# Attention and channel mixing on eight cores: one pace for the woven work, jobs that run into the next quarter, first keys between input rows, and the token difference on VectorE

## The chip, the cores and the metric

The kernel runs on one Trainium2 chip, the same program on its 8 cores, each with one sequence of the batch and no exchange between them. The metric is the device time in microseconds of the slowest core. TensorE is called PE here, VectorE DVE, ScalarE ACT, GpSimd POOL and SyncE SP, as in the profile.

## What is computed

For each of 8 sequences of 2048 tokens by 1024 channels: an attention layer (its own layer norm, 16 heads of 64, rotary positions, a bilinear matrix per head on the keys), a layer norm of the sum with the input, then a channel-mixing feed-forward that uses each token and the one ahead of it, and a layer norm again. Cut from the reference:

```python
xn = (x - mu) / jnp.sqrt(var + LN_EPS) * gamma
q, k, v = xn @ Wq, xn @ Wk, xn @ Wv            # to heads
q = apply_rotary(q, cos, sin) * DHEAD ** (-0.5)
k = apply_rotary(k, cos, sin)
kt = jnp.einsum('bhnd,hde->bhne', k, W_bilinear)
attn = jax.nn.softmax(jnp.einsum('bhid,bhjd->bhij', q, kt), axis=-1)
attention = (attn @ v) @ Wo
x = _layernorm(x + attention)
x_prev = jnp.concatenate([zeros, x[:, :-1, :]], axis=1)
xr = mu_r * x + (1.0 - mu_r) * x_prev
xk = mu_k * x + (1.0 - mu_k) * x_prev
out = sigmoid(xr @ W_r.T) * (square(relu(xk @ W_k.T)) @ W_v.T)
x = _layernorm(x + out)
```

## The kernel before, in words

Each engine has a program written by hand, and waits on semaphores. What is done in which order comes from one list of jobs, made by `_make_plan` (line 84): START (all ahead of attention), DURING (woven into attention) and AFTER (behind it). Every engine walks through the same lists and does its part of each job in order.

Attention is 512 units: 32 blocks (4 quarters of 512 query tokens, 8 pairs of heads in each) of 16 units of 128 keys. A unit is, on PE, the scores into psA or psB (`qk`), later the product with the values into psO (`pv`) and the sums of the exponentials into psL (`sums`); on ACT it is one exponential of 128x1024 (line 738), whose bias comes from CVEC. CVEC holds a bound of each block's scores: `sq` squares queries or keys, `n` (one slot of PE) sums the squares into a PSUM bank and DVE takes their maximum into NRM, `nd` sends them through DRAM to all partitions, and `ch` makes the constants: two products on DVE (PRD), then a power and a scaling on POOL. Constants of blocks 0 to 7 come from `ch` 0 to 3, those of the second quarter's blocks 8 to 15 from `ch` 4, and so on. ACT waits for them ahead of the first exponential of a block, lines 733 and 734.

PE takes units in groups of four, and the other work between them. A clock of its own, `now` in units, says when a job may go on: each of its slots (a matmul of 512 columns) moves `now` by 1/`_rate(job)`, "gap" moves it without work, "until" sets it. With a rate of 3 a unit has three slots; a transpose job ("t") has rate 1.0. ACT, DVE and POOL do their part of a job in the group of two units (`GROUP`, `AT_GROUP`) in which its last slot falls. In groups without other work PE has only the units themselves. The other work writes to two PSUM banks in turn (psF, psG), START and AFTER to more.

Jobs: "ln1" layer norm of 512 input rows, "x" transposes of one channel tile of them, "v" values of 128 tokens, "e" and "o" the even and odd halves of a query or key item (DVE multiplies with the tables into TROT, POOL combines to EO, for queries SP copies EO to QT), "b" the bilinear product of a key item. Quarter one (units 0 to 127) carries the second half of the values and the query items 20 to 31. Each later quarter carries the rest of the layer for the quarter of tokens ahead of it: "wo" output projection, "ln2", "t" transposes of a channel tile with the token difference and both mixes, "k" keys of the feed-forward, "r" and "w" gate and output, "ln3". The last quarter's is done in AFTER.

At the end of each block DVE does `release` (line 963: copy psO to OST, copy the sums, reciprocal) and `spread` (line 973: eight copies of 32x256 into RSP), and POOL does `scale` (line 640), the product into QT. For block 31 DVE does that product itself (line 1001). In "t" ACT copies the transposed tile to YTB (line 708), DVE keeps the last column in PRV, POOL subtracts neighbouring columns into TMIX (line 620), and DVE's `mix` makes XK and XR from TMIX and YTB (line 958). In "w" DVE makes GV from the gate (a tanh on ACT, line 728) and adds to Y (lines 936, 942); `second_residual` takes the statistics of the tile of the job ahead (line 766), POOL makes the factors (`deviation`, lines 527 to 533), and ACT or DVE normalises (lines 672, 781).

```python
            def exponentials(u):
                blk = u // NTC
                if u % NTC == 0:
                    s.wait_ge(e_cv, blk // 2 + 1 if blk < NPR else NQD + blk // NPR)
```

## Time and profile before

| | us |
|---|---|
| median of the 3 runs shown | 989.37 |
| lowest and highest of them | 979.63, 1015.49 |
| the profiled execution | 977.45 |
| its span, slowest core (core 4) | 975.9 |
| spans of the eight cores | 966.8 to 975.9 |

All rows below are of core 4 in the profiled execution, whose times start at the span's start. Busy times of PE are those of matmuls that overlap in a pipeline, so starts of successive ones tell its pace, not their durations. A unit's number is the number of its exponential on ACT: exponential 0 starts at 167.8 us, 32 at 221.9, 128 at 367.7, 140 at 379.8, 268 at 548.2, 396 at 718.5, and the last at 876.0.

### The profile page before, as it was taken

How to read it: one execution, taken by the hardware profiler on the slowest of the kernel's cores; microseconds unless marked ns; L12 is line 12 of the kernel's file. 1: busy time of each engine (PE TensorE's matmuls, PEld its weight loads, DVE VectorE, ACT ScalarE, POOL GpSimd, SP SyncE). 2: the span in 40 equal slices, each digit the busy share in tenths (PEclk: the TensorE clock that was granted, in tenths of full speed). 3: DMA queues.
4: the chain of work that ended last, by engine and by line, in shares of the span. 5: the costliest groups of instructions: out<-in, count | busy, mean ns of one | idle time of the engine just before them, and what ended most of it. 6: DMA issues, size and time to landing. Idle time of an engine off the chain costs nothing.

```text
span 975.9 us, 20114 instructions; the slowest of 8 cores (966.8 to 975.9 us)
## 1 busy us (share of the span) xinstructions
PE 835.7 (86%) x6183; PEld 337.7 (35%) x6272; DVE 536.2 (55%) x1006; ACT 652.4 (67%) x695; POOL 296.0 (30%) x383
## 2 busy tenths in 40 slices
...
GB/s 203 256 220 69 33 35 15 11 2 3 29 82 66 33 15 143 117 48 10 78 57 64 164 115 39 7 81 50 82 151 111 86 5 170 46 129 172 2 1 87
DMA packets 24907, 75.33 MB, mean 77 GB/s; under 512 B 5352, under 2 KB 10856, under 8 KB 20072
## 3 DMA queue, kind: packets, MB, share of 16 engines
...
q8 instruction: 58, 0.95, 0.4%
q14 instruction: 41, 0.34, 0.1%
...
## 4 chain that ended last, share of the span: by engine, by line
PE 61%; issue 13%; DVE 10%; ACT 8%; POOL 4%; DMA 2%; SPq 1%; another core or an unknown queue 1%; DVEq 0%; POOLq 0%; ACTq 0%
PE psO L1241 10%; ACT PB L738 6%; PE psA L1218 6%; PE psL L1251 6%; PE psB L1218 5%; PE psG L1176 4%; PE psF L1188 4%; PE psG L1115 3%; PE psF L1065 2%; PE psF L1115 2%; PE psG L1065 2%; PE psF L1097 2%; DVE BNS L766 2%; PE psF L1165 2%; DVE XR L958 2%
## 5 line engine op out<-in xcount | busy, mean ns | idle before, releaser
L738 ACT ACTIVATE PB<-psA,CVEC 128x1024 bf16<-128x1024 f32 x256 | 285.7, 1116 | 144.1 <-PE psA L1218 139.6
L738 ACT ACTIVATE PB<-psB,CVEC 128x1024 bf16<-128x1024 f32 x256 | 284.2, 1110 | 0.0
L1241 PE MATMUL psO<-PB,VT 128*64 128x512 bf16 x1024 | 142.9, 396 | 2.2 <-DVE OST L968 1.4
L1218 PE MATMUL psB<-QT,KTT 64*128 64x512 bf16 x512 | 101.9, 390 | 28.4 <-ACT PB L738 27.8
L642 POOL TENSOR_TENSOR QT<-OST,RSP 128x512 bf16<-128x512 f32 x31 | 43.0, 1388 | 238.4 <-DVE RSP L979 225.5
L1218 PE MATMUL psA<-QT,KTT 64*128 64x512 bf16 x512 | 102.6, 397 | 11.7 <-ACT PB L738 8.9
L571 POOL TENSOR_TENSOR EO<-TROT,TROT 128x512 bf16<-128x512 f32 x64 | 79.9, 1269 | 104.0 <-DVE TROT L836 89.4
L1251 PE MATMUL psL<-PB,ONES 128*32 128x256 bf16 x2048 | 83.6, 280 | 0.0
L979 DVE COPY RSP<-RCP 32x256 f32<-32x256 f32 x256 | 75.3, 294 | 8.3
L1241 PEld LDWEIGHTS psO<-PB,VT 128*64 128x64 bf16 x1024 | 48.0, 110 | 65.4 <-issue 43.7
L527 POOL TENSOR_SCALAR RS<-MV 128x1 f32<-128x1 f32 x48 | 16.6, 345 | 163.1 <-DVE MV L776 162.8
L1251 PEld LDWEIGHTS psL<-PB,ONES 128*32 128x32 bf16 x2048 | 41.9, 96 | 61.6 <-issue 60.9
L1218 PEld LDWEIGHTS psA<-QT,KTT 64*128 64x128 bf16 x512 | 25.1, 93 | 107.0 <-issue 107.0
L971 DVE RECIPROCAL RCP<-RCP 128x256 f32<-128x256 f32 x32 | 56.1, 1752 | 3.3
L606 POOL TENSOR_TENSOR QT<-TMIX 128x512 bf16<-128x512 f32 x32 | 33.1, 1041 | 62.9 <-DVE TMIX L927 62.9
L968 DVE COPY OST<-psO 128x512 f32<-128x512 f32 x32 | 22.0, 686 | 53.4 <-PE psL L1251 53.4
L620 POOL TENSOR_TENSOR TMIX<-YTB 128x512 f32<-128x512 f32 x32 | 37.8, 1193 | 41.5 <-DVE YTB L912 21.4
L1176 PE MATMUL psG<-WF,XR 128*128 128x512 bf16 x176 | 47.5, 380 | 2.5 <-issue 2.1
L1218 PEld LDWEIGHTS psB<-QT,KTT 64*128 64x128 bf16 x512 | 29.5, 94 | 55.6 <-issue 48.2
L936 DVE SCALAR_TENSOR_TENSOR GV<-GATE,psF 128x512 f32<-128x512 f32 x24 | 16.1, 672 | 57.4 <-ACT GATE L728 27.8
L766 DVE BATCH_NORM_STATS2 BNS<-Y 128x6 f32<-128x512 f32 x64 | 44.1, 689 | 5.0 <-DVE Y L894 4.3
L1188 PE MATMUL psF<-WF,QT 128*128 128x512 bf16 x183 | 46.4, 380 | 0.3 <-issue 0.3
...
## 6 DMA issues: line engine op xcount, KB each, us to landing
...
```

The lines of the kernel that those rows point to most:

```text
L571: g.tensor_tensor(out=EO[it % 2][x][:], in0=tr[2 * x][:], in1=tr[2 * x + 1][:], op=op).then_inc(c_po, 1)
L642: g.tensor_tensor(out=cs(QT, blk % NPR, blk // NPR), in0=OST[:], in1=RSP[:], op=ALU.mult).then_inc(f_ntt, 1)
L738: s.activation(out=PB[u % (2 * NPV)][:], in_=SBANK[u % 2][:], func=AF.Exp, scale=f32(0.125), bias=CVEC[:, blk:blk + 1]).then_inc(f_exp, 1)
L766: v.bn_stats(out=BNS[b][:, 6 * h:6 * h + 6], in_=src).then_inc(l_st, 1)
L971: v.reciprocal(out=RCP[:], in_=RCP[:]).then_inc(f_rc, 1)
L979: v.tensor_copy(out=RSP[r:r + 32, c0:c0 + 256], in_=RCP[32 * q:32 * q + 32, :]).then_inc(f_sp, 1)
L1115: ins = t.matmul(out, wt[:, lo:lo + 128], cs(XBF, cc, nt), start=(cc == 0), stop=(cc == NCH - 1))
L1176: ins = t.matmul(out, XR[:, lo:lo + 128], wf[:, 512 * cc:512 * cc + 512], start=(cc == 0), stop=(cc == NCH - 1))
L1188: ins = t.matmul(out, QT[:, lo:lo + 128], wf[:, 512 * cc:512 * cc + 512], start=(cc == 0), stop=(cc == NCH - 1))
L1218: ins = t.matmul(SBANK[u % 2][:, 512 * hh:512 * hh + 512], KTT[64 * hh:64 * hh + 64, 2048 * pr + 128 * kc:2048 * pr + 128 * kc + 128], QT[ ...
L1241: t.matmul(PSO[64 * hh:64 * hh + 64, :], VT[:, lo:lo + 64], PB[u % (2 * NPV)][:, 512 * hh:512 * hh + 512], start=(kc == 0), stop=(kc == NT ...
L1251: ins = t.matmul(PSL[32 * q:32 * q + 32, 0:256], ONES32[:], PB[u % (2 * NPV)][:, 256 * q:256 * q + 256], start=(kc == 0), stop=(kc == NTC ...
```

## The change

It has six parts.

1. *Pace.* `_rate` gives 2.55 slots a unit to the projections and norms of quarter one, 2.6 to the work of the next two quarters and 2.95 to that of the third (3.0 before). The jobs of quarter one end at unit 127.8 (108.7 before), the blocks of the first two feed-forward quarters at 267 and 395 (254 and 382), so over the start of the next quarter; the next starts at 139, 267.25 and 395 (140, 268 and 396). Norm 5 comes at 128.8 and `ch` 4 in group 130 (before: 110.7 and group 110); `sq` 6 and 7, norms 6 and 7, `ch` 5 and `nd` 6 move from units 116 to 122 in among the output projections of the second quarter (145 to 158). New square tiles SQL take those squares, as the residual tiles XRES lie over SQ, and SP loads residuals after norm 5.
2. *Start.* Key items 0 and 1 and the product of item 0 stand ahead of the transposes of input rows 3, items 2 to 4 among the values. Input tiles 12 to 15 lie elsewhere, so item 0 needs not wait for them; the first table is asked for once tile 7 has landed, and the first key weights ahead of the tiles of rows 3.
3. *Difference.* DVE's `mix` subtracts into TMIX; POOL's part of "t" goes.
4. *Last release.* ACT copies psO to OST and does four of the eight copies into RSP, the other two pairs stay on DVE.
5. *Last quarter's statistics.* DVE takes the statistics of a tile right behind its own sum.
6. *Last normalisations.* ACT does those of tiles 0 and 1 behind the tanh of tiles 2 and 3, and those of 2 and 3 in "ln3".

```diff
@@ _make_plan @@
+    start += [("ln1", 0)] + rows(0) + [("ln1", 1)] + values(0) + rows(1)
+    start += [("ln1", 2)] + values(1) + rows(2) + [("ln1", 3)]
+    start += item(0) + item(1) + [("b", 0)] + rows(3) + values(2)
+    start += item(2) + [("b", 1)] + values(3) + item(3) + [("b", 2)] + item(4) + [("b", 3)]
...
-    first += [("gap", 2.0), ("n", "q", 5), ("ch", NQD), ("nd", NQD + 1),
-              ("gap", 6.0), ("sq", "q", 6), ("gap", 2.0), ("n", "q", 6), ("sq", "q", 7),
-              ("gap", 2.0), ("n", "q", 7), ("ch", NQD + 1), ("nd", NQD + 2), ("ffn",)]
+    first += [("gap", 1.0), ("n", "q", 5), ("ch", NQD), ("nd", NQD + 1), ("ffn",)]
...
+        if j == 0:
+            jobs[6:6] = [("n", "q", 7), ("ch", NQD + 1), ("nd", NQD + 2)]
+            jobs[4:4] = [("n", "q", 6), ("sq", "q", 7)]
+            jobs[2:2] = [("sq", "q", 6)]
...
-        first += [("until", 128.0 * (j + 1) + 12.0)] + ffn(j, 1)
+        first += [("until", 128.0 * (j + 1) + 11.0)] + ffn(j, 1)
@@ _rate @@
-    return 3.0 if job[0] in ("v", "e", "o", "n") else 3.0
+    if job[0] in ("v", "e", "o", "n"):
+        return 2.55
+    return 2.6 if job[1] < NNT - 2 else 2.95
@@ sync_program @@
-            y.wait_ge(s_x[15], 16)
             for nt in range(NNT):
+                y.wait_ge(s_x[15 if nt else 7], 16)
                 y.dma_start(out=TAB[nt][:], in_=tab_h[nt]).then_inc(s_tab[nt], 16)
...
-                    y.wait_ge(e_nm, INDEX[("n", "q", 7)] + 1)
+                    y.wait_ge(e_nm, INDEX[("n", "q", 5)] + 1)
@@ pool_program @@
                         load_x(2)
+                        load_wk(0)
                         load_x(3)
-                    elif nt == 1:
-                        g.wait_ge(s_x[15], 16)
-                        load_wk(0)
...
-                elif kind == "t":
...
-                    g.tensor_tensor(out=TMIX[i % 2][:], in0=yt[:, 1:513], in1=yt[:, 0:512],
-                                    op=ALU.subtract).then_inc(t_m1, 1)
@@ act_program @@
-                elif kind == "w" and job[1] == NNT - 1 and job[2] == 1 and job[3] > 0:
-                    normalise(16 + 8 * job[1] + 4 + job[3] - 1, job[3] - 1)
                 elif kind == "ln3" and job[1] == NNT - 1:
+                    normalise(16 + 8 * job[1] + 6, 2)
                     normalise(16 + 8 * job[1] + 7, 3)
...
+                    _, j, h, tt = job
+                    if j == NNT - 1 and h == 1 and tt >= 2:
+                        normalise(16 + 8 * j + 4 + tt - 2, tt - 2)
...
+            s.wait_ge(f_pv, NU)
+            s.wait_ge(f_ntt, NBLK - 1)
+            s.copy(out=OST[:], in_=PSO[:]).then_inc(f_oc, 1)
+            s.wait_ge(f_rc, NBLK)
+            for q in range(2, 4):
+                for r in (64, 96):
+                    s.copy(out=RSP[r:r + 32, 256 * (q - 2):256 * (q - 2) + 256],
+                           in_=RCP[32 * q:32 * q + 32, :]).then_inc(f_sp, 1)
@@ dve_program @@
-                    if i % 8 > 0:
+                    if i % 8 > 0 and j < NNT - 1:
                         second_residual(j, i - 1)
...
+                    if j == NNT - 1:
+                        second_residual(j, i)
...
+                v.tensor_tensor(out=TMIX[i % 2][:], in0=yt[:, 1:513], in1=yt[:, 0:512],
+                                op=ALU.subtract).then_inc(t_m1, 1)
                 v.wait_ge(t_m1, i + 1)
...
-                v.tensor_copy(out=OST[:], in_=PSO[:]).then_inc(f_oc, 1)
+                if blk < NBLK - 1:
+                    v.tensor_copy(out=OST[:], in_=PSO[:]).then_inc(f_oc, 1)
...
-                for q in range(4):
+                for q in range(4 if blk < NBLK - 1 else 2):
```

Where DVE stands at the end of quarter one. NRM is a norm's maximum, PRD the products of `ch`, TROT an item's multiplications, OST, RCP and RSP the release and spread of a block. Before:

```order
L845 TENSOR_TENSOR SQ_92<-QT 128x512
L845 TENSOR_TENSOR SQ_93<-QT 128x512
L836 TENSOR_TENSOR TROT_83<-psG,TAB_77 128x512
L836 TENSOR_TENSOR TROT_84<-psG,TAB_77 128x512
L857 TENSOR_REDUCE NRM<-psF 128x1
L875 TENSOR_TENSOR PRD<-KMX,NRB 128x4 x2
L968 COPY OST<-psO 128x512
L969 COPY RCP<-psL 128x256
L971 RECIPROCAL RCP<-RCP 128x256
L979 COPY RSP<-RCP 32x256 x8
L845 TENSOR_TENSOR SQ_90<-QT 128x512
```

After:

```order
L855 TENSOR_TENSOR SQ_92<-QT 128x512
L855 TENSOR_TENSOR SQ_93<-QT 128x512
L846 TENSOR_TENSOR TROT_83<-psG,TAB_77 128x512
L846 TENSOR_TENSOR TROT_84<-psG,TAB_77 128x512
L867 TENSOR_REDUCE NRM<-psF 128x1
L987 COPY OST<-psO 128x512
L988 COPY RCP<-psL 128x256
L990 RECIPROCAL RCP<-RCP 128x256
L885 TENSOR_TENSOR PRD<-KMX,NRB 128x4 x2
L998 COPY RSP<-RCP 32x256 x8
L904 TENSOR_TENSOR Y<-psG,XRES_123 128x512
```

`ch` 4 (PRD) stood ahead of the release of block 6, behind the maximum of norm 4; now it stands behind the maximum of norm 5 and behind the release of block 7. Line 857 is 867 now, 875 is 885, and 968, 969, 971 and 979 are 987, 988, 990 and 998.

ACT at the very end: GATE is the tanh, Y the normalisation. Before, and then after:

```order
L728 ACTIVATE GATE_115<-psF 128x512
L728 ACTIVATE GATE_116<-psA 128x512
L672 ACTIVATE Y<-Y,NM_157,RS_153 128x1024
L728 ACTIVATE GATE_115<-psB 128x512
L672 ACTIVATE Y<-Y,NM_158,RS_154 128x1024
L728 ACTIVATE GATE_116<-psO 128x512
L672 ACTIVATE Y<-Y,NM_159,RS_155 128x1024
L672 ACTIVATE Y<-Y,NM_160,RS_156 128x1024
```

```order
L728 ACTIVATE GATE_119<-psF 128x512
L728 ACTIVATE GATE_120<-psA 128x512
L728 ACTIVATE GATE_119<-psB 128x512
L673 ACTIVATE Y<-Y,NM_161,RS_157 128x1024
L728 ACTIVATE GATE_120<-psO 128x512
L673 ACTIVATE Y<-Y,NM_162,RS_158 128x1024
L673 ACTIVATE Y<-Y,NM_163,RS_159 128x1024
L673 ACTIVATE Y<-Y,NM_164,RS_160 128x1024
```

The tanh of tile 2 stood behind the normalisation of tile 0, that of tile 3 (the last) behind that of tile 1. Now tile 2's has none ahead of it, and the last stands behind tile 0's.

PE before attention: MATMUL psX<-IDF,XTL are the transposes of "x", <-XBF,WK the key halves, <-EO,WBB the product. After:

```order
L1103 MATMUL psG<-IDF,XTL_66 128x128
L1135 MATMUL psA<-XBF,WK_72 128x512 x16
L1135 MATMUL psB<-XBF,WK_72 128x512 x16
L1147 MATMUL psO<-EO_86,WBB_98 128x512
L1147 MATMUL psL<-EO_86,WBB_98 128x512
L1147 MATMUL psO<-EO_87,WBB_99 128x512
L1147 MATMUL psL<-EO_87,WBB_99 128x512
L1103 MATMUL psF<-IDF,XTL_67 128x128
L1103 MATMUL psF<-IDF,XTL_68 128x128
L1103 MATMUL psF<-IDF,XTL_69 128x128
L1103 MATMUL psF<-IDF,XTL_70 128x128
```

Before, the transposes of rows 3 (XTL_67 to XTL_70, eight tiles) and four value jobs on each side of them stood ahead of the first key half; now 32 slots of keys and the first product stand ahead of these transposes.

## Rows read from the trace of the kernel before

**Rows 1.** The page, part 1: busy us (share of the span) xinstructions of each engine.

```profile
PE 835.7 (86%) x6183; PEld 337.7 (35%) x6272; DVE 536.2 (55%) x1006; ACT 652.4 (67%) x695; POOL 296.0 (30%) x383
```

**Rows 2.** Windows: stretch, length, busy (count) of PE, PEld, DVE, ACT, POOL; PEclk, DMA, GB/s.

```profile
167.80:367.70 199.90, 173.82 (x1333) 61.75 (x1352) 91.73 (x184) 138.98 (x136) 47.47 (x43) 0.91 0.14 30
367.70:379.90 12.20, 9.59 (x96) 3.00 (x96) 5.05 (x11) 12.20 (x14) 1.80 (x2) 1.00 0.77 179
379.90:548.10 168.20, 151.31 (x1294) 58.83 (x1312) 96.92 (x186) 141.76 (x145) 46.71 (x58) 1.00 0.34 73
...
718.40:877.20 158.80, 145.74 (x1204) 56.47 (x1220) 89.29 (x171) 129.84 (x133) 41.56 (x53) 0.98 0.45 95
```

**Rows 3.** Timeline of PE, a dense group; start us, us, engine, line, work.

```profile
254.89 0.39 PE L1218 MATMUL psA<-QT,KTT 64*128 64x512 bf16 x2
...
260.31 0.39 PE L1218 MATMUL psA<-QT,KTT 64*128 64x512 bf16 x2
```

**Rows 4.** Timeline of PE, two jobs of eight matmuls at the end.

```profile
957.74 1.89 PE L1176 MATMUL psO<-WF,XR 128*128 128x512 bf16 x8
959.47 1.89 PE L1188 MATMUL psL<-WL,QT 128*128 128x512 bf16 x8
```

**Rows 5.** Timeline of PE, waits at norm jobs; [idle before <-releaser].

```profile
296.07 0.59 PE L1115 MATMUL psG<-XBF,WQ 128*128 128x512 bf16 x1 [2.88 <-DVE TROT L826]
...
356.03 0.62 PE L1137 MATMUL psG<-SQ,ONES 128*32 128x512 bf16 x4 [5.15 <-DVE SQ L845]
```

**Rows 6.** Timelines of PE, DVE and POOL: norm, release, maximum, constants.

```profile
360.81 0.40 PE L1137 MATMUL psF<-SQ,ONES 128*32 128x512 bf16 x4
...
347.88 0.69 DVE L968 COPY OST<-psO 128x512 f32<-128x512 f32 x1 [3.33 <-PE psL L1251]
...
349.00 1.75 DVE L971 RECIPROCAL RCP<-RCP 128x256 f32<-128x256 f32 x1
...
361.33 0.69 DVE L857 TENSOR_REDUCE NRM<-psF 128x1 f32<-128x512 f32 x1 [2.46 <-PE psF L1137]
...
364.13 0.24 POOL L586 TENSOR_SCALAR CVEC<-PRD 128x8 f32<-128x8 f32 x1 [0.16 <-POOL PRD L583]
```

**Rows 7.** Timelines of DVE and POOL, two channel tiles of the last mixing.

```profile
909.17 0.74 DVE L958 SCALAR_TENSOR_TENSOR XK<-TMIX,MUKC,YTB 128x512 bf16<-128x512 f32 x1
909.83 1.52 DVE L958 SCALAR_TENSOR_TENSOR XR<-TMIX,MURC,YTB 128x512 bf16<-128x512 f32 x1
...
911.40 0.74 DVE L958 SCALAR_TENSOR_TENSOR XK<-TMIX,MUKC,YTB 128x512 bf16<-128x512 f32 x1
...
909.45 1.35 POOL L620 TENSOR_TENSOR TMIX<-YTB 128x512 f32<-128x512 f32 x1 [1.54 <-DVE YTB L912]
```

**Rows 8.** Timeline of DVE, release of the last block.

```profile
880.12 0.68 DVE L968 COPY OST<-psO 128x512 f32<-128x512 f32 x1
...
883.10 2.62 DVE L979 COPY RSP<-RCP 32x256 f32<-32x256 f32 x8
885.82 0.69 DVE L1001 TENSOR_TENSOR QT<-OST,RSP 128x512 bf16<-128x512 f32 x1
```

**Rows 9.** Timelines of PE, DVE and POOL around input rows 3.

```profile
55.22 3.40 PE L1097 MATMUL psA<-WVB,XBF 128*128 128x512 bf16 x15 [0.25 <-ACT XBF L685]
...
65.28 0.30 PE L1083 MATMUL psO<-IDF,XTL 128*128 128x128 f32 x1 [1.31 <-ACT XTL L680]
...
60.62 1.28 DVE L766 BATCH_NORM_STATS2 BNS<-XTL 128x6 f32<-128x512 f32 x2
...
82.60 2.50 POOL L571 TENSOR_TENSOR EO<-TROT,TROT 128x512 bf16<-128x512 f32 x2 [18.80 <-DVE TROT L836]
```

**Rows 10.** Timelines of ACT and DVE, the last tile.

```profile
964.90 0.58 ACT L728 ACTIVATE GATE<-psO 128x512 f32<-128x512 f32 x1
...
970.77 1.24 ACT L672 ACTIVATE Y<-Y,NM,RS 128x1024 f32<-128x1024 f32 x1 [0.29 <-POOL NM L533]
...
967.24 0.67 DVE L942 SCALAR_TENSOR_TENSOR Y<-GV,Y 128x512 f32<-128x512 f32 x1
```

57 lines of the change are left out of this document (26 added, 31 removed).

## The prediction

> **What bounds the kernel now.** I read the cores first (all between 966.8 and 975.9 us, so the page's core stands for all), then the busy shares [rows 1], then the 512 exponentials of attention, one a unit, as a clock of their own: how long a stretch of units takes [rows 2]. TensorE is busy 86%, ScalarE 67%, and the reader is to see that attention lasts from 167.8 to 877.2, 709.4 of 975.9 us, and has two paces. Where other work is woven in, a group of four units with twelve slots takes 260.31 - 254.89 = 5.42 us [rows 3]; a slot is 1.73/8 = 0.216 us (two jobs of eight matmuls start at 957.74 and 959.47 [rows 4]). So four units cost 5.42 - 12 x 0.216 = 2.83 us of TensorE by themselves, 0.71 a unit, and 1.36 with three slots. Where nothing is woven in, TensorE would need 0.71, but ScalarE needs 1.01 a unit (twelve exponentials fill the 12.2 us from 367.7 [rows 2]). Each such sparse unit throws away 0.30 us of TensorE. Then I set each stretch against that ideal. Units 0 to 127 take 199.9 us; 109 dense and 19 sparse ones would be 148.2 + 19.2 = 167.4, so 32.5 us are waits and half clock: the granted clock is 0.91 there, 1.00 and 0.98 in the later rows. There a unit is 168.2/128 = 1.31 us on average, here 1.56.
>
> **Pace and gaps.** Ideal times, dense units x pace + sparse x 1.01; the 16 units with transposes of each later quarter keep their rate and are left out on both sides.
> Quarter one: 328 slots of projections and twelve or so of norms. Before, 109 x 1.36 + 31 x 1.01 = 179.5 us to unit 140. After, at 2.55 slots a unit costs 0.71 + 0.55 = 1.26: 128 x 1.26 + 11 x 1.01 = 172.4 us to unit 139. Gain 7.1.
> First feed-forward quarter: 256 slots in 85.3 units and 26.7 sparse ones are 143.0 us. After, at 2.6 a unit costs 1.27, with two norm jobs: 99.3 x 1.27 + 13 x 1.01 = 139.2. Gain 3.8. Second: 143.0 to 138.5, gain 4.5. Third, rate 2.95 and one unit more: 130.8 to 131.2, loss 0.4. Together 15.0 us. Bounds 8 (if the short gaps served ScalarE's copies, and TensorE now waits there) and 16.
>
> **Waits in quarter one.** They sit at the norm jobs. A one-slot job between two of eight leaves the two PSUM banks no time to be read, so TensorE waits 2.88 us for DVE; a square that stands behind a reciprocal costs 5.15 us; and the matmuls behind such a wait take 0.62 in place of 0.40 us, which is the lower clock level, 1.2 GHz [rows 5, 6]. The second kind goes: the squares of the last two norms move to units 145 and 150, and stand seven units ahead of their sums. The first kind stays at five places, of 1 to 2 us each; norm 2 still meets a release (of block 5, where it met that of block 4) and keeps near 2 us and some half clock. I take 13 of the 32.5 us as left, bounds 6 and 30. Two norm jobs in the second quarter cost 1.5.
>
> **A new wait at unit 128.** The constants of blocks 8 to 15 now come from a `ch` job in group 130, while ScalarE's exponential 128 waits for them (line 734). Queued behind it are all later exponentials, and TensorE's scores of unit 130 wait for it. Ahead of the constants on DVE stand the norm's maximum and the whole release of block 7. From the norm's matmul to the maximum 0.5 us; maximum, product, POOL's root and scaling 364.37 - 361.33 = 3.0; release, now between them, 350.75 - 347.88 = 2.9 [rows 6]. Exponential 127 ends about when the values of its group may start, and those, the sums and the norm take 2.2 us. Together 8.6 us, in a stretch that ScalarE bounds, so no slack hides it; with 1.4 us of half clock behind it, 10 us. Bounds 6 and 14. So of the waits of quarter one 32.5 - 13 - 10 = 9.5 us are gained.
>
> **The difference on DVE.** Today POOL takes it in 1.35 us and DVE's two mixes follow. The mix that meets POOL's work takes 1.52 us, the other 0.74, and a channel tile 911.40 - 909.17 = 2.23 [rows 7]. On DVE a tile is two tiny copies, 0.13, the difference 0.69 (as the product of 128x512 in [rows 8]) plus 0.17 for the wait on itself, and two mixes 0.655 apart: 2.30 us. That is the same: +0.3 us over eight tiles in the tail; in each of the three quarters in attention the first tile comes 1.35 - 0.69 = 0.7 us sooner, an estimate. Bounds over the kernel -3 and +12, the latter with mixes that stay as slow as the mean of the two rows.
> By the Trainium skill (SBUF — State Buffer, "Who interferes with whom") a DVE instruction with two SBUF inputs and a GpSimd instruction that reads SBUF hold one port pair in turn, and the later one waits to the end of the other. The trace agrees, with 1.52 against 0.74. By that rule both mixes fall to 0.74; without it, at the mean of 1.13, a tile would be 3.1 us and the tail 6 us longer.
>
> **Before attention.** Two key items and one product now stand ahead of input rows 3. TensorE starts on them at 55.2 and reaches the product 32 slots later, at 62.1. DVE ends the statistics of rows 3, which are ahead, only at 62.3 [rows 9]; then four multiplications at 0.65 and POOL's pair, 2.50: 62.3 + 2.6 + 0.2 + 2.5 = 67.6. So TensorE waits 5.5 us where it waited some 2.6 for rows 3 (two waits like the 1.31) and some 0.7 at the product. Loss 2.2, and part of a further stretch at half clock: 3 us. Bounds: 8 lost (tables or bilinear weights come late, as more is asked of the DMA before rows 3) and 1 gained. The earlier loads themselves are hidden behind the work on rows 0 to 2.
>
> **Tail.** The last release runs from 880.12 to 885.82, with a first copy of 0.68 and eight small ones 0.31 apart [rows 8]. ScalarE takes the first and four of the eight. If its small copy costs what DVE's does, 1.9 us go; if twice that, 0.7. I take 1.3. At the end ScalarE's queue holds the last tanh behind a normalise that waits for POOL: it starts at 964.90, though its matmuls ended at 959.6 [rows 4, 10]. With only the normalise of tile 0 ahead, whose factors are there some 8 us sooner, the last tanh does not hold DVE: the last matmuls end at 961.4, and the same steps as today follow: product 0.9, then from 967.24 to 970.77 3.5, then 1.24: 967.1, not 972.0. Gain 4.9. Tail 1.3 + 4.9 - 0.3 = 5.9, bounds 3 and 7.
>
> **Sum.** 15.0 + 9.5 - 1.5 + 2.1 (mixing in three quarters) - 3 + 5.9 = 28.0 us. The profiled execution took 977.45 (span 975.9 and 1.5 around it): 949.4. The runs shown have a median of 989.37, 12 above the profiled one, and a lowest of 979.63, 2 above it. I add the 2: 951.
>
> **Rivals.** (a) *Most is given back.* All 32.5 us of waits stay, since they hang on the norm jobs, and these are as many; unit 128 costs its 10 besides: 28.0 - 19.5 = 8.5 gained, 969. For it: five of seven norm jobs keep their neighbours. Against: the dearest one loses its cause.
> (b) *The new wait hides.* If something else always comes later than the constants, 10 us more are gained: 941. Against: nothing of ScalarE's stands between exponentials 127 and 128.
> (c) *Slower: DVE becomes the bound in the mixing.* Place: eight tiles in each of four quarters, for which the key matmuls wait. If DVE's three operations of a tile, now side by side, cost 1.52 each as the slow mix does, a tile takes 4.7 us in place of 2.3; 32 tiles are 77 us, less some 5 of slack: 951 + 72 = 1023, slower than before. It decides from 28.0/32 = 0.9 us a tile, an operation of 0.95 us. For it: DVE is one queue and gets all of it. Against: 0.74 with POOL still [rows 7].
> (d) *The half of it:* the rate of 2.55 does nothing where DVE or SP, not TensorE, sets the pace of quarter one. That costs the 7.1 and ends inside the range, at 958.
>
> **Numbers.** The forecast with (d) has 0.62, its own range is 940 to 962; (a) 0.20; (b) 0.11; (c) 0.07, with its mild forms. The range of 936 to 973 takes in (a), (b) and the 12 us by which a median can stand above the best. A measurement of this kernel tells about 2% from no change. Faster by over 2% is nearly all of the forecast and of (b): 0.73. Within 2%: (a) and the rest of the forecast, 0.21. Slower: 0.06.
>
> **What would show it.** Exponentials of quarter one 1.26 us apart where nothing waits; one gap of 8 to 9 us ahead of exponential 128, ended by the constants; all mixes near 0.74; TensorE waiting about 5 us near 62 us for POOL's first pair; the last tanh before 961. It is wrong if mixes stay above 1 us, if units 0 to 127 still take over 190 us, or if the wait at 128 is under 3 us.

## The result, and the profile after

The changed kernel takes 990.5 us (median of 10 runs, lowest 989.1), the kernel before 977.6 beside it: ratio 1.0138, interval 1.0124 to 1.0152. It is 1.4% slower; the forecast was 951 us. Some executions of every kernel have a lower granted clock on the cores of one die and take some per cent longer; ratios leave these out, medians of times do not. The profiled execution took 992.02 us (span 990.5, cores 982.8 to 990.5).

Where this went is read from the exponentials of ScalarE, one a unit, on all eight cores: the time from one to another, median of the cores; the end is that of ScalarE's last instruction. Medians of stretches add up only roughly. (In the experiments the kernel before takes 977 to 991 us from one set of runs to another. Where it takes more, the profiles beside it have the difference ahead of exponential 32: in only_difference exponential 0 comes at 180.9 us, and 32 follows it by 53.8, not 51.2. So kernels are compared by ratio within a set and by these stretches, which a second profile of the changed kernel gives again within 1.2 us.)

| from to (unit) | before | after | difference | predicted |
|---|---|---|---|---|
| start to 0 | 167.4 | 169.9 | +2.5 | +3 |
| 0 to 120 | 185.3 | 164.9 | -20.4 | |
| 120 to 144 | 28.5 | 38.5 | +10.0 | 0 to 144: -16.6 |
| 144 to 168 | 30.6 | 37.6 | +7.0 | |
| 168 to 256 | 118.8 | 120.1 | +1.3 | |
| 256 to 272 | 19.3 | 26.9 | +7.6 | 144 to 272: -2.3 |
| 272 to 320 | 67.1 | 64.0 | -3.1 | |
| 320 to 384 | 85.0 | 87.3 | +2.3 | |
| 384 to 400 | 18.3 | 27.0 | +8.7 | 272 to 400: -4.5 |
| 400 to 448 | 67.6 | 71.7 | +4.1 | |
| 448 to 511 | 83.7 | 84.1 | +0.4 | 400 to 511: +0.4 |
| 511 to the end | 95.3 | 90.2 | -5.1 | -5.9 |

The mixing's -2.1 has no row of its own. At unit 120 the changed kernel is 20.4 - 2.5 = 17.9 us ahead; from there to 511 it loses 38.3, and the tail gives 5.1: 15.3 us slower, against 14.6 between the two profiled spans.

All rows of the changed kernel below are of core 6. The page, part 1, against [rows 1]. TensorE stands there with 18 us more, but [rows 1] lack the records of 89 of its 6272 matmuls. On cores with all records it is busy 839.9 to 846.3 us before and 849.3 to 854.6 after, some 9 us more for the same matmuls; how much of that is the lower clock was not worked out.

```profile
PE 853.9 (86%) x6272; PEld 335.9 (34%) x6272; DVE 543.5 (55%) x1033; ACT 655.4 (66%) x700; POOL 255.1 (26%) x351
```

Windows from exponential to exponential, against [rows 2]: units 0 to 120, 120 to 128, 128 to 144, 144 to 168, 192 to 256, 264 to 272. The columns are those of [rows 2].

```profile
170.30:337.80 167.50, 159.55 (x1258) 56.41 (x1256) 79.41 (x153) 130.29 (x128) 36.82 (x34) 0.97 0.14 30
337.80:356.90 19.10, 12.21 (x116) 4.50 (x115) 14.06 (x31) 8.48 (x9) 8.06 (x7) 0.97 0.15 39
356.90:376.30 19.40, 15.78 (x115) 4.66 (x115) 1.16 (x2) 16.66 (x17) 2.43 (x3) 0.77 0.80 169
376.30:413.90 37.60, 31.17 (x251) 10.72 (x251) 23.96 (x52) 25.32 (x25) 7.58 (x14) 0.95 0.34 78
448.50:534.00 85.50, 82.73 (x675) 29.97 (x673) 39.28 (x73) 70.44 (x72) 16.48 (x18) 1.00 0.28 51
544.60:560.90 16.30, 11.22 (x82) 3.55 (x80) 7.08 (x11) 8.49 (x10) 5.65 (x9) 0.79 0.44 109
```

The reader is to see two kinds of row. From 448.5 to 534.0 TensorE is busy 82.7 of 85.5 us at full clock and still needs 1.335 us a unit, where 1.27 was forecast: no long wait, and no gain. The short rows have holes, and granted clocks of 0.77 (behind the hole at 128) and 0.79 (around the one at 264).

**The hole ahead of exponential 128.** Timelines of PE (norm 5), DVE, POOL and ACT.

```profile
350.29 0.39 PE L1157 MATMUL psF<-SQ,ONES 128*32 128x512 bf16 x4
...
358.15 0.61 PE L1238 MATMUL psA<-QT,KTT 64*128 64x512 bf16 x2 [7.47 <-ACT PB L741]
...
350.80 0.69 DVE L867 TENSOR_REDUCE NRM<-psF 128x1 f32<-128x512 f32 x1 [1.46 <-PE psF L1157]
351.41 0.68 DVE L987 COPY OST<-psO 128x512 f32<-128x512 f32 x1
...
354.20 0.17 DVE L885 TENSOR_TENSOR PRD<-KMX,NRB 128x4 f32<-128x4 f32 x2
...
356.45 0.24 POOL L599 TENSOR_SCALAR CVEC<-PRD 128x8 f32<-128x8 f32 x1 [0.16 <-POOL PRD L596]
...
356.89 1.11 ACT L741 ACTIVATE PB<-psA,CVEC 128x1024 bf16<-128x1024 f32 x1 [8.50 <-POOL CVEC L599]
```

It is the forecast gap, step by step: 8.50 us against 8.6, the release standing between the maximum and the products, and the scores behind it at 0.61 us in place of 0.39 (the 1.2 GHz level).

**A hole that was not forecast**, at the end of the first feed-forward block (and again at 730.76, with 5.28 us): timelines of DVE, POOL and PE.

```profile
541.48 2.49 DVE L998 COPY RSP<-RCP 32x256 f32<-32x256 f32 x8
547.29 0.69 DVE L946 SCALAR_TENSOR_TENSOR GV<-GATE,psF 128x512 f32<-128x512 f32 x1 [3.32 <-PE psF L1208]
547.90 0.68 DVE L778 BATCH_NORM_STATS2 BNS<-Y 128x6 f32<-128x512 f32 x1
...
549.12 0.63 POOL L542 TENSOR_SCALAR RS<-MV 128x1 f32<-128x1 f32 x1 [6.57 <-DVE MV L788]
...
551.10 1.26 POOL L643 TENSOR_TENSOR QT<-OST,RSP 128x512 bf16<-128x512 f32 x1
...
552.61 1.01 PE L1085 MATMUL psG<-WF,QT 128*128 128x512 bf16 x2 [5.03 <-POOL QT L643]
```

The projections of the next block need the scale of block 15 (L643). Its input was spread at 543.97, but POOL had come to a deviation (L542) for output tile 2, whose statistics DVE takes only behind its work on tile 3 (L946, then L778). Before, the feed-forward block ended at unit 254, so that no output tile of the quarter stood ahead of that scale. By the Trainium skill (PSUM — Partial Sum Buffer, "Engine vs sequencer instructions") the queues of ScalarE, VectorE and GpSimd are strictly first in, first out; the trace agrees, POOL idles 6.57 us, the last 5.15 of them with the scale's input ready.

**The pace.** Timeline of PE in the changed kernel, with the second halves of two groups, and of ACT under the first; behind them a second half of a group in the kernel before (core 4).

```profile
461.40 0.39 PE L1238 MATMUL psA<-QT,KTT 64*128 64x512 bf16 x2
461.63 0.38 PE L1238 MATMUL psB<-QT,KTT 64*128 64x512 bf16 x2
461.94 0.39 PE L1185 MATMUL psF<-XK,WF 128*128 128x512 bf16 x1
462.17 1.46 PE L1185 MATMUL psG<-XK,WF 128*128 128x512 bf16 x6
463.56 0.39 PE L1238 MATMUL psA<-QT,KTT 64*128 64x512 bf16 x2
464.21 0.39 PE L1238 MATMUL psB<-QT,KTT 64*128 64x512 bf16 x2 [0.27 <-ACT PB L741]
...
467.05 0.38 PE L1238 MATMUL psB<-QT,KTT 64*128 64x512 bf16 x2
467.37 1.68 PE L1185 MATMUL psF<-XK,WF 128*128 128x512 bf16 x7
468.88 0.38 PE L1185 MATMUL psG<-XK,WF 128*128 128x512 bf16 x1
469.20 0.39 PE L1238 MATMUL psA<-QT,KTT 64*128 64x512 bf16 x2
469.64 0.39 PE L1238 MATMUL psB<-QT,KTT 64*128 64x512 bf16 x2
...
461.95 1.11 ACT L741 ACTIVATE PB<-psA,CVEC 128x1024 bf16<-128x1024 f32 x1 [0.93 <-PE psA L1238]
462.96 1.11 ACT L741 ACTIVATE PB<-psB,CVEC 128x1024 bf16<-128x1024 f32 x1
```

```profile
489.84 0.38 PE L1218 MATMUL psB<-QT,KTT 64*128 64x512 bf16 x2
490.15 1.47 PE L1176 MATMUL psG<-WF,XR 128*128 128x512 bf16 x6
491.46 0.81 PE L1188 MATMUL psF<-WF,QT 128*128 128x512 bf16 x3
...
492.43 0.39 PE L1218 MATMUL psB<-QT,KTT 64*128 64x512 bf16 x2
```

The other work's slots of a group stand in two places: some before its second pair of scores (with the values and sums, 1.5 us), the rest behind it. In the second place there are nine slots before, and eight or seven after; yet from one score into psB to the next it is 2.59 us with nine, 2.59 with eight and 2.58 with seven. The score waits for the exponential that reads psB, and that ends 464.07 - 461.63 = 2.44 us behind the score ahead: 0.3 us to the exponential of psA, two exponentials, 0.14 to the score. So the second half stood at ScalarE's two exponentials already (called the floor below), and only the slots of the first half, 2.6 in place of 3, shorten a group: 0.4 x 0.216 = 0.09 of its 5.42 us, where 0.34 were forecast.

**The rest.** In this order: norm 6 among the projections (three rows of DVE and PE), a transpose of the third feed-forward block, the first product, the last tanh, and two mixes of the tail.

```profile
383.49 1.36 DVE L855 TENSOR_TENSOR SQL<-QT 128x512 bf16<-128x512 bf16 x4
...
388.75 0.69 DVE L904 TENSOR_TENSOR Y<-psF,XRES 128x512 f32<-128x512 f32 x1
...
389.80 0.59 PE L1085 MATMUL psF<-WO,QT 128*128 128x512 bf16 x1 [3.25 <-DVE Y L904]
...
777.75 0.30 PE L1174 MATMUL psG<-IDF,Y 128*128 128x128 f32 x1 [1.74 <-ACT YTB L709]
...
69.25 0.58 PE L1147 MATMUL psO<-EO,WBB 64*128 64x512 bf16 x1 [6.45 <-DMA WBB<-wb]
...
979.18 0.60 ACT L728 ACTIVATE GATE<-psO 128x512 f32<-128x512 f32 x1 [1.73 <-PE psO L1196]
...
925.89 0.75 DVE L976 SCALAR_TENSOR_TENSOR XK<-TMIX,MUKC,YTB 128x512 bf16<-128x512 f32 x1
926.56 0.75 DVE L976 SCALAR_TENSOR_TENSOR XR<-TMIX,MURC,YTB 128x512 bf16<-128x512 f32 x1
```

The last tanh no longer stands behind a normalisation (1.73 us of idle, ended by its matmuls), and both mixes take 0.75, where one took 1.52 [rows 7].

### The profile page after: what moved, and what is told of

It is laid out like the page before. It is cut to its first block, busy times and chain, and to the rows that moved or that the text cites. A ratio compares the mean times of both kernels' runs of the same rounds, so it can differ in the third digit from the quotient of the medians.

```text
span 990.5 us, 20144 instructions; the slowest of 8 cores (982.8 to 990.5 us)
## 1 busy us (share of the span) xinstructions
PE 853.9 (86%) x6272; PEld 335.9 (34%) x6272; DVE 543.5 (55%) x1033; ACT 655.4 (66%) x700; POOL 255.1 (26%) x351
## 3 DMA queue, kind: packets, MB, share of 16 engines
q0 software_dynamic: 9536, 48.50, 25.9%
## 4 chain that ended last, share of the span: by engine, by line
PE 64%; issue 11%; DVE 10%; ACT 6%; DMA 3%; POOL 3%; SPq 1%; DVEq 1%; ACTq 0%; POOLq 0%
PE psO L1261 12%; PE psL L1271 7%; PE psA L1238 6%; PE psB L1238 6%; PE psG L1196 4%; ACT PB L741 4%; PE psF L1208 4%; PE psG L1135 2%; PE psF L1135 2%; PE psF L1117 2%; PE psG L1085 2%; DVE BNS L778 2%; DMA WBB<-wb 2%; PE psF L1185 2%; PE psG L1185 2%
## 5 line engine op out<-in xcount | busy, mean ns | idle before, releaser
L643 POOL TENSOR_TENSOR QT<-OST,RSP 128x512 bf16<-128x512 f32 x31 | 41.3, 1332 | 254.4 <-DVE RSP L998 254.4
L998 DVE COPY RSP<-RCP 32x256 f32<-32x256 f32 x252 | 79.9, 317 | 7.4
L946 DVE SCALAR_TENSOR_TENSOR GV<-GATE,psF 128x512 f32<-128x512 f32 x24 | 16.2, 673 | 86.6 <-PE psF L1208 81.3
L542 POOL TENSOR_SCALAR RS<-MV 128x1 f32<-128x1 f32 x48 | 15.1, 314 | 177.8 <-DVE MV L788 177.4
L1196 PE MATMUL psG<-WF,XR 128*128 128x512 bf16 x192 | 51.0, 381 | 0.0
L1208 PE MATMUL psF<-WF,QT 128*128 128x512 bf16 x192 | 50.6, 381 | 0.0
L778 DVE BATCH_NORM_STATS2 BNS<-Y 128x6 f32<-128x512 f32 x64 | 44.1, 690 | 5.8 <-DVE Y L904 3.9
L987 DVE COPY OST<-psO 128x512 f32<-128x512 f32 x31 | 21.4, 689 | 42.1 <-PE psL L1271 42.1
L1135 PE MATMUL psG<-XBF,WQ 128*128 128x512 bf16 x112 | 30.2, 389 | 2.4 <-DVE TROT L836 2.4
## 6 DMA issues: line engine op xcount, KB each, us to landing
XTL<-xres POOLq DMA_DIRECT2D x16, 512.0 KB, 17.9
```

Of the source, the lines that this page charges most:

```text
L643: g.tensor_tensor(out=cs(QT, blk % NPR, blk // NPR), in0=OST[:], in1=RSP[:], op=ALU.mult).then_inc(f_ntt, 1)
L778: v.bn_stats(out=BNS[b][:, 6 * h:6 * h + 6], in_=src).then_inc(l_st, 1)
L998: v.tensor_copy(out=RSP[r:r + 32, c0:c0 + 256], in_=RCP[32 * q:32 * q + 32, :]).then_inc(f_sp, 1)
L1135: ins = t.matmul(out, wt[:, lo:lo + 128], cs(XBF, cc, nt), start=(cc == 0), stop=(cc == NCH - 1))
L1196: ins = t.matmul(out, XR[:, lo:lo + 128], wf[:, 512 * cc:512 * cc + 512], start=(cc == 0), stop=(cc == NCH - 1))
L1208: ins = t.matmul(out, QT[:, lo:lo + 128], wf[:, 512 * cc:512 * cc + 512], start=(cc == 0), stop=(cc == NCH - 1))
```

## Experiments

Stretches are medians of eight cores from the profile of each kernel; ratios are to the kernel before, run beside it, with their intervals where the runs gave one.

### The change in four pieces, each alone on the kernel before

**only_pace** (part 1: rates, starts, norms and constants; the diff of the change without the rest).

> The kernel before with the first part of the change alone (rates of 2.55, 2.6 and 2.95, blocks that run into the next quarter, later norms and constants). Theory: the change is slower because of this part, by new waits at unit 128 and at the two quarter boundaries, so it alone is 12 to 17 us slower than the kernel before (about 992). Rival: the pace is a gain as predicted and something else costs the time; then this kernel takes 955 to 970.

Measured: 1.0141 [1.0104, 1.0178], 1004.4 us. Exponentials 0 to 511 take 718.9 us (704.5 before, 722.7 in the changed kernel). This part alone loses as much as the whole change. But the four parts do not add up: only_pace, only_difference and only_tail together make 1.0141 + 0.0005 - 0.0069 = 1.0077, and only_start shows no loss clear of noise, against 1.0138. Of the 6 us between (an estimate; the intervals allow some 5), the stretches show the changed kernel 1.5 slower than only_pace over 320 to 384 and 2.6 over 400 to 448; the cause was not looked for.

**only_start** (part 2).

> The kernel before with the second part alone (first keys between input rows). Both traces have exponential 0 at 170.3 against 167.8 us, and nothing behind it depends on the start: 2 to 3 us slower than before (980). Rival: the start also shortens the first units, which wait for keys; then within 1 us of before.

Measured: exponential 0 comes 1.9 us later, but 0 to 511 takes 702.1, 2.4 less, and the tail 1.1 more. The slowest core takes 974.7 us (975.9 before), the median core 972.7 (970.0): one profile does not tell 2 to 3 us from nothing. The times of the runs (976 to 994, 1081) give no ratio. The first units do not shorten by more than 0.4 us (0 to 32), so the rival's reason is not seen either.

**only_difference** (part 3).

> The kernel before with the difference on DVE alone. Theory: -2 to +1 us (the prediction's -1.8). Rival: DVE's queue holds the mixing stages, where the changed kernel lost 4 us between exponentials 424 and 448; then 4 to 10 us slower.

Measured: 1.0005 [0.9982, 1.0028]. Units 400 to 448 take 67.2 (67.6 before), the tail 95.0 (95.3). The rival falls; the theory's -1.8 us lies within the interval, and so does nothing.

**only_tail** (parts 4, 5 and 6).

> The kernel before with parts 4, 5 and 6 alone (last release, statistics, last normalisations). The prediction's 6.2 us (1.3 and 4.9) less: 971 to 973 us. Rival: the tail of the changed kernel is shorter only by what the order of the last normalisations gives, and the rest is taken back by ACT's small copies: 973 to 976.

Measured: 0.9931 [0.9908, 0.9954], 983.5 against 990.1 us: 6.6 less. The tail takes 88.9 in place of 95.3 us. The theory holds; the rival of small copies falls.

### One suspected cause taken out of the changed kernel

**own_stats**

```diff
-                    if i % 8 > 0 and j < NNT - 1:
-                        second_residual(j, i - 1)
...
-                    if j == NNT - 1:
-                        second_residual(j, i)
+                    second_residual(j, i)
```

> The changed kernel, with DVE taking the statistics of a tile right behind its own sum in every quarter, not in the last alone. Theory: at units 264 and 392 TensorE's first output projection waits 5.0 and 5.3 us for POOL's scale of the last block, and that stands in POOL's queue behind a deviation whose statistics DVE takes only one job later. Then both waits go and units 256 to 272 and 384 to 400 take 20 to 22 us each, not 26.9 and 27.0 (medians of the eight cores): 10 to 13 us faster than the changed kernel. Rival: the projection waits because the scale itself is late (release and spread of the block); then the stretches keep 25 us or more and the kernel is within 3 us of the changed one.

Measured: 256 to 272 falls from 26.9 to 21.4, 384 to 400 from 27.0 to 21.1: the queue was the cause of 5.6 and 5.9 us. But 272 to 320 rises by 3.6 and 400 to 424 by 4.3, and 0 to 511 gains 3.7 us only, not 10 to 13. The runs (median 1003.2, 990.5 before) give no ratio. In both places DVE now waits for residual tiles, on every core (timeline of DVE, core 3):

```profile
746.70 0.69 DVE L904 TENSOR_TENSOR Y<-psG,XRES 128x512 f32<-128x512 f32 x1 [7.85 <-DMA XRES<-xres]
```

**const_early**

```diff
-    first += weave(items[3], {1: [("n", "q", 3)], 2: [("nd", NQD)], 5: [("sq", "q", 4)],
-                              7: [("n", "q", 4), ("sq", "q", 5)]})
-    first += [("gap", 1.0), ("n", "q", 5), ("ch", NQD), ("nd", NQD + 1), ("ffn",)]
+    first += weave(items[3], {1: [("n", "q", 3)], 2: [("nd", NQD)], 3: [("sq", "q", 4)],
+                              5: [("n", "q", 4), ("sq", "q", 5)],
+                              7: [("n", "q", 5), ("ch", NQD), ("nd", NQD + 1)]})
+    first += [("ffn",)]
```

> The changed kernel with sq 4, norm 4 and sq 5 two jobs earlier, and norm 5, constants 4 and nd 5 ahead of the last query half, so ahead of the release of block 7. Theory: exponential 128 no longer waits for its constants; units 120 to 128 take 11 to 13 us, not 19.1, and the kernel is 6 to 9 us faster than the changed one. Rival: the wait only moves (to the norms that are now closer together, or to the release); then units 80 to 144 together (95.9 us in the changed kernel) lose under 3 us.

Measured: 120 to 128 falls from 19.1 to 13.0, but 80 to 120 rises from 57.4 to 62.8 (TensorE waits 4.72 us for DVE's TROT at a norm), 80 to 144 gains 1.8, and 144 to 168 takes 42.3 (37.6): TensorE waits 4.59 us for DVE's sum of the first projection, and that for the first residual tile, which SP asks for 22 us behind exponential 128, not 7 (core 7 of both). SP holds the residuals back until the query rows of the last item have landed; it issues the last of these rows at about 382.4, beside two 1 MB loads of POOL (376.51 and 381.64), and waits 13.0 us for them (waits of SP, core 7; us in total, times, longest):

```profile
SPq L423 <- DMA QT<-EO: 13.0, 1, 13.0
```

Whether the loads make that wait was not tried. The rival's case: 0 to 511 takes 725.8, longer than the changed kernel's 722.7. The runs (median 1011.5, 990.5 before) give no ratio.

**early_split** (const_early, and SPLIT at 0.5)

```diff
-SPLIT = 1.0
+SPLIT = 0.5
```

> const_early with SPLIT at 0.5 in place of 1.0: the other work's slots fall some 1.3 before the second pair of scores of a group and some 9 behind it, not 2.6 and 7.8. Theory: in the dense stretches TensorE's second half of a group is held at 2.58 us by two exponentials of ScalarE, whether it has 7, 8 or 9 slots, so that fewer slots only help in the first half; with 1.3 and 9 both halves come near 2.6 us: 1.29 to 1.31 us a unit where the changed kernel has 1.335 (192 to 256: 82.5 to 84 us, not 85.5; 320 to 384: 84 to 85.5, not 87.3), 6 to 12 us faster than const_early in all. Rival: the slots themselves, or ScalarE's other work, set 1.33; then these stretches stay within 0.7 us.

Measured: 192 to 256 takes 83.2 (85.5), 320 to 384 82.9 (87.3): 1.30 us a unit. A group, core 5, timeline of PE: 5.18 us from 484.38 to 489.56, with one slot in the first half and nine in the second.

```profile
484.38 0.39 PE L1239 MATMUL psA<-QT,KTT 64*128 64x512 bf16 x2
...
486.46 0.39 PE L1186 MATMUL psG<-XK,WF 128*128 128x512 bf16 x1
486.78 0.39 PE L1239 MATMUL psA<-QT,KTT 64*128 64x512 bf16 x2
487.19 0.39 PE L1239 MATMUL psB<-QT,KTT 64*128 64x512 bf16 x2
487.51 1.47 PE L1186 MATMUL psG<-XK,WF 128*128 128x512 bf16 x6
488.82 0.81 PE L1186 MATMUL psF<-XK,WF 128*128 128x512 bf16 x3
489.56 0.39 PE L1239 MATMUL psA<-QT,KTT 64*128 64x512 bf16 x2
```

The theory of the floor holds in the dense stretches: both halves now take 2.6 us. In all it gains 2.4 us, not 6 to 12: 168 to 192 loses 2.4 and, at the rate of 2.95, 448 to 504 loses 1.6. Ratio 1.0167 [1.0141, 1.0193].

**norms_gap** (norms 6 and 7 leave the projections)

```diff
+    first += [("gap", 1.0), ("sq", "q", 6), ("gap", 2.0), ("n", "q", 6), ("sq", "q", 7),
+              ("gap", 2.0), ("n", "q", 7), ("ch", NQD + 1), ("nd", NQD + 2)]
...
-            jobs[6:6] = [("n", "q", 7), ("ch", NQD + 1), ("nd", NQD + 2)]
-            jobs[4:4] = [("n", "q", 6), ("sq", "q", 7)]
-            jobs[2:2] = [("sq", "q", 6)]
```

> The changed kernel with the squares and norms 6 and 7, constants 5 and nd 6 in the gap of units 129 to 137, not among the output projections of units 145 to 158. Theory: units 144 to 168 (37.6 us, 30.6 before) lose 5 to 7 us, since no one-slot sum stands among jobs of eight slots and behind DVE's sums any more, and units 128 to 144 gain under 2: the kernel is 4 to 6 us faster than the changed one. Rival: that stretch is slow by the release of block 8 and the rate, whatever the norms do: within 2 us.

Measured: 144 to 168 takes 30.6, as before; 128 to 144 loses 3.9, and 0 to 511 gains 5.1 us. Ratio 1.0095 [1.0070, 1.0120].

**phase**

```diff
-        first += [("until", 128.0 * (j + 1) + 11.0)] + ffn(j, 1)
+        first += [("until", 128.0 * (j + 1) + (11.0, 11.0, 11.64)[j])] + ffn(j, 1)
```

> The changed kernel with the third feed-forward block starting at unit 395.64, not 395.0, so that its transposes stand in the groups as in the kernel before (at 424.33, not 423.69). Theory: units 424 to 448 lose their waits of 1.7 to 2.1 us for ScalarE's copy of a transposed tile (40.0 us in the changed kernel) and take 35.5 to 37 us: 3 to 4.5 us faster than the changed kernel. Rival: the waits come from the difference that DVE now takes, so the phase does nothing: 39 us or more.

Measured: 424 to 448 takes 33.8 us (40.0), 1.8 less than in the kernel before, and 0 to 511 takes 7.4 less than in the changed kernel, more than expected; ratio 1.0100 [1.0073, 1.0126]. TensorE's waits for ScalarE's copies of transposed tiles in this stretch, 6.1 us in three (core 2 of the changed kernel), are gone. The rival falls: with the difference still on POOL (only_pace, core 2) these waits stand too, 5.6 us in three. Why the stretch takes 37.5 us in only_pace and 40.0 in the changed kernel stays open.

**changed_again**

> The changed kernel once more, as a reference for the other kernels of this call: ratio 1.011 to 1.016 to the kernel before, and per stretch the medians of the first profile within 0.5 us behind exponential 32.

Measured: median 1006.6 against 991.0, with a lowest of 990.9, and no ratio; the stretches agree as expected, 320 to 384 (86.5 and 87.3) and 400 to 448 (72.9 and 71.7) excepted.

### Only quarter one keeps the pace

**quarter1_only**

```diff
-        first += [("until", 128.0 * (j + 1) + 11.0)] + ffn(j, 1)
+        first += [("until", 128.0 * (j + 1) + 12.0)] + ffn(j, 1)
...
-    return 2.6 if job[1] < NNT - 2 else 2.95
+    return 3.0
```

(and the diff of norms_gap).

> The changed kernel with the feed-forward blocks back at the rate of 3.0 and the starts at 140, 268 and 396, and norms 6 and 7 in the gap ahead of 140; quarter one keeps the rate of 2.55 and the late constants. Theory: only quarter one gains from the new pace; from unit 144 on this kernel is the kernel before (744.9 to 745.5 us less the tail's 5), to unit 128 it is the changed one (184.1, 200.0 before), so about 977.6 + 2 - 12 + 4 - 5 = 963 to 969 on an undisturbed chip, ratio 0.985 to 0.991. Rival: the feed-forward pace of 2.6 was worth something and its loss shows: ratio above 0.995.

Measured: 0.9867 [0.9832, 0.9902]. It beats both kernels: over 144 to 511 it takes 487.1 us, the changed kernel 518.9. So the feed-forward quarters (their rates, their starts and the place of norms 6 and 7 together) cost the difference. The rival falls.

**quarter1_275** (the rate of quarter one 2.75)

> quarter1_only with the rate of quarter one at 2.75: its jobs end at unit 118.6, norm 5 and constants 4 come at 119.6, ahead of the release of block 7, and norms 6 and 7 at 133 to 135.7. Theory: the 8 us at exponential 128 go (units 120 to 128 below 11 us), and the denser units 0 to 120 give back 3 to 5 us of the gain: 3 to 6 us faster than quarter1_only, ratio 0.979 to 0.985. Rival: the wait at 128 only covered what the rate now costs: within 2 us of quarter1_only.

Measured: 0.9897 [0.9857, 0.9938]. 120 to 128 takes 8.0 us, but 80 to 120 63.3 (56.6) and 128 to 144 25.6 (22.0). The rival's case.

**values_275** (2.75 for the values alone, squares 6 at unit 132, norms 6 and 7 at 135 and 139)

> quarter1_only with the rate of 2.75 for the values alone (items and norms keep 2.55): norm 5 and constants 4 come at unit 125, ahead of the release of block 7, norms 2 and 3 meet no release, and norms 6 and 7 stand at 135 and 139. Theory: what quarter1_275 gave back came from where the norms fell, so here units 120 to 128 take under 14 us and 128 to 144 under 21, with units 80 to 120 at 57 to 60: 4 to 8 us faster than quarter1_only, ratio 0.978 to 0.984. Rival: every place ahead of unit 128 costs as much as the wait at 128: within 2 us of quarter1_only (0.987).

Measured: 0.9847 [0.9831, 0.9863]. 120 to 128 takes 12.9, 80 to 120 60.9, 128 to 144 25.9; the ratio is within the interval of quarter1_only. The wait at 128 goes at about its own price, which is the rival's case.

**norms_spaced** (quarter1_only with squares 6 at 133, norms at 136 and 139)

> quarter1_only with squares 6 at unit 133 and norms 6 and 7 at 136 and 139, in place of 130, 132 and 135. Theory: units 128 to 144 (22.0 us in quarter1_only, 18.1 in the kernel before) lose 2 to 3 us, as the squares no longer wait for SP's rows and for one another: ratio 0.983 to 0.986. Rival: these units pay for the release of block 8 and the half clock behind the wait at 128: no change.

Measured: 0.9844 [0.9826, 0.9862]; 128 to 144 takes 20.2 (22.0), 1.8 less where 2 to 3 were expected.

**values_split** (values_275, and in both places that use SPLIT)

```diff
-SPLIT = 1.0
+def _split(u):
+    return 0.5 if u < 128 else 1.0
```

> values_275 with SPLIT at 0.5 for units under 128 and 1.0 behind them. Theory: units 32 to 80 take 63.3 us as in early_split (64.9 without), units 0 to 120 gain 2 to 4 us in all: ratio 0.975 to 0.982. Rival: the norm and copy work of DVE and ScalarE falls into worse places and takes it back: within 1 us of values_275.

Measured: 0.9817 [0.9790, 0.9844], 958.3 us: the fastest version with a ratio, 1.8% under the kernel before. 32 to 80 takes 62.5 (64.7), 80 to 120 58.3 (60.9): the floor holds in quarter one too. Ahead of norm 6 TensorE still waits (timeline of PE, core 5):

```profile
363.69 0.62 PE L1157 MATMUL psG<-SQL,ONES 128*32 128x512 bf16 x4 [4.06 <-DVE SQL L855]
```

**split_spaced** (values_split with 133, 137 and 139)

> values_split with squares 6 at unit 133, norm 6 at 137 and norm 7 at 139, in place of 132, 135 and 139. Theory: TensorE's wait of 4.06 us for the squares behind the release of block 7 goes, units 128 to 144 take 20 to 23 us, not 25.9, and the kernel is 3 to 5 us faster than values_split: ratio 0.976 to 0.980, the fastest of all. Rival: norm 7 then meets the projections and takes it back: 0.981 or more.

Measured: 128 to 144 falls to 23.3, but 0 to 511 takes 691.8 us against 692.2, and the runs (957.7 to 1022) give no ratio: not shown to be faster. The theory's 3 to 5 us fail, though that stretch gains 2.5.

### The feed-forward pace with its waits mended

**all_mended** (own_stats, phase and norms_gap together)

> The changed kernel with the three repairs together: own statistics in all quarters, norms 6 and 7 in the gap, and the third block at 395.64. Theory: the pace of 2.6 gives nothing in the feed-forward blocks even without these waits (a group of ten or eleven slots is as long as one of twelve), and the later ends of the blocks still cost: units 192 to 256 85.5 us and 320 to 384 86 to 87.5, and the kernel is 4 to 9 us slower than quarter1_only (ratio 0.990 to 0.996). Rival: the pace was right and only the waits took it: as fast as quarter1_only or faster (0.987 or less).

Measured: 0.9983 [0.9971, 0.9995]: 1.4% behind norms_spaced, run beside it, more than expected. 192 to 256 takes 86.6 and 320 to 384 87.3 (85.0 each before), 400 to 424 35.6. The theory holds, and the rival, that the pace was right and only the waits took it, falls.

**loads_later**

```diff
+                    elif (h, tt) == (1, 0) and j < NNT - 1:
+                        load_wf(8 * j + 2)
+                        load_wf(8 * j + 3)
...
-                        if h == 0 or j + 2 < NNT:
+                        if h == 0:
```

> all_mended with POOL's two loads of 1 MB (the key weights of the next block) issued in the fifth projection job of that block and not behind the last output job of the block ahead. Theory: they hold up the residual tiles, for which DVE waits 6.0 and 4.2 us at about unit 410; units 400 to 424 fall from 35.6 to 31 to 33 us on the median core, and the kernel is 2 to 5 us faster than all_mended (ratio 0.993 to 0.996). Rival: the residual tiles are late because they are asked for late; then 400 to 424 stays at 35 us or more.

Measured: 400 to 424 falls to 32.2, 0 to 511 from 705.8 to 700.6; 984.2 us against 990.2 for the kernel before, without an interval. The same tile's sum in the two kernels, all_mended (core 2) first, then loads_later (core 3):

```profile
719.65 1.37 POOL L533 DMA_DIRECT2D WF<-wkf  x2 [0.20 <-issue]
...
741.65 0.69 DVE L901 TENSOR_TENSOR Y<-psG,XRES 128x512 f32<-128x512 f32 x1 [5.96 <-DMA XRES<-xres]
```

```profile
731.54 0.69 DVE L904 TENSOR_TENSOR Y<-psG,XRES 128x512 f32<-128x512 f32 x1 [1.06 <-PE psG L1081]
...
735.19 1.43 POOL L533 DMA_DIRECT2D WF<-wkf  x2 [0.15 <-issue]
```

With the two 1 MB loads behind it, the tile's sum waits for its own matmuls only. On all eight cores DVE's waits for residual tiles in these stretches (1.3 to 6.0 us each in all_mended) are gone; none over 0.5 us is left. So the loads were the collision that own_stats brought to light. In the kernel before it does not arise: there POOL asks for the loads at 539.25 and SP for the first residual at 553.84 (core 4), 14.6 us later.

This kernel also gives the price of the pace itself, with the later ends of the blocks that come of it. With every wait named here mended, units 144 to 511 take 493.3 us, against 487.1 in quarter1_only, which has the rate of 3.0 there.

## Why the prediction was wrong

1. *Pace, -15.0.* The step "at 2.55 slots a unit costs 0.71 + 0.55" (and 0.71 + 0.56 in the feed-forward) failed. It took TensorE's sum for a whole group, and did not ask whether each half of it was TensorE's. The second half stands at ScalarE's two exponentials, 2.58 us, with nine slots or seven (timelines; early_split, values_split). Feed-forward units cost 1.335 us in place of the 1.27 forecast, 64 of them 85.5 and 87.3 against 85.0 before. In quarter one, units 32 to 80, where TensorE hardly waits in either kernel, take 64.9 us (66.2 before), 1.35 a unit where 1.26 was forecast. The lower bound of 8 for this term was too high, and it can turn to a loss: a unit that turns from sparse to dense costs 1.335 - 1.01 = 0.33 us, while a dense one saves 0.02. By the prediction's own sum with 1.335, the first feed-forward quarter is 99.3 x 1.335 + 13 x 1.01 = 145.7 us against 143.0 before, an estimate; two such quarters lose some 5 us, and loads_later, with the waits mended, shows 6.2.
2. *Waits of quarter one, -19.5 without the new gap.* Right in kind. Units 0 to 120 gained 20.4: 8.5 in 0 to 32, 1.3 in 32 to 80, 11.0 in 80 to 120. So nearly all of it lies where norm jobs stand, and little is pace. In 0 to 32 TensorE waited 4.8 us for copies of values, and 0.7 after; in 80 to 120 it waited 13.3 us for DVE, and 2.9 after (medians of the cores). One of the first, behind a one-slot norm at 189.84, before (core 4):

```profile
192.37 2.72 PE L1097 MATMUL psF<-QT,XBF 128*128 128x512 bf16 x7 [2.13 <-ACT VT L691]
```

   With the gap of point 3, 0 to 144 gained 10.3 us and not the 16.6 forecast; the 6.3 us missing are about what the pace was to give there, 7.1.
3. *The gap at unit 128, +10.* Right in mechanism and size: 8.50, and +10.0 over units 120 to 144. Rival (b), that the wait hides, falls. Getting rid of the gap by moving norms cost about as much elsewhere (const_early, quarter1_275, values_275).
4. *Norms 6 and 7 in the second quarter, +1.5.* Mis-sized: +7.0, all of which norms_gap takes back in that stretch. The square was the wait looked for; what TensorE waits for is the projection's own bank, whose sum stands on DVE behind release, squares and spread (3.25 us), and its matmuls behind that wait take 0.6 in place of 0.4 us. That is the prediction's own first kind of wait, a one-slot job between two of eight, which it put at 1 to 2 us each there and at 1.5 for both norms here.
5. *A step that was missing: what the blocks run into.* The prediction moved the ends to 267 and 395 and priced no wait there. The stretches over the two starts lost 7.6 and 8.7 us, and 5.6 and 5.9 of these were the scale behind a deviation (own_stats); behind it lay loads that meet the residuals (loads_later).
6. *The third block, +0.4.* Missing too: its new start moved the transposes against ScalarE's copies, +4.4 over 424 to 448 (phase).
7. *Difference, -2.1 + 0.3.* No gain shown: 1.0005, with an interval of some 2.3 us to each side (only_difference). Rival (c), DVE as the bound, falls: both mixes take 0.75. By the Trainium skill (SBUF — State Buffer, "Who interferes with whom") a DVE instruction with two SBUF inputs contends with a GpSimd instruction that reads SBUF, so that without POOL's subtraction neither mix should be held up; 0.75 and 0.75 agree.
8. *Start, +3.* Exponential 0 came 2.5 later; the wait was 6.45 us and not 5.5, its end set by the bilinear weights' landing, which the prediction had among its bounds. What the part costs in all is not settled by only_start.
9. *Tail, -5.9.* -5.1 in the changed kernel, -6.4 alone.

The misses of points 4, 5 and 6 and most of that of point 1 lie in the feed-forward quarters: forecast -6.4 behind unit 144, measured +28.3 to unit 511. Rival (a) kept the waits of quarter one but had none of these. (Its 969 should be 951 + 19.5 = 970.5 by the prediction's own terms.) What stays open: why the four parts lose some 6 us less apart than together, why 168 to 192 moves by a microsecond or two between versions, and what part 2 costs alone.
